# Part of VectorE's work between two chunks of a Mamba and MoE block goes to ScalarE, and the first scan of a chunk moves in among the late expert pairs

## What was changed

Five edits. (1) In the passes that have both experts and a following scan, `d_bu` and the first scan of the next pass move up in VectorE's order, between the steps of the second late pair. (2) ScalarE makes `x_norm_in` for chunks 2 and 3 as x * rstd + shift, with shift = -mean * rstd from one small VectorE operation. (3) ScalarE copies the router's logits out of PSUM for chunks 0 to 3. (4) The tanh of expert pairs 0 and 1 stands ahead of the router's copy and of the quarter's other pieces, and the gate and up product of pair 1 stand one quarter earlier on VectorE. (5) The token weights are scaled in one operation with a broadcast sum in place of four.

```diff
 # ScalarE
+            def norm_apply(c):
+                sca.wait_ge(root_ready, c - 1)
+                sca.wait_ge(piece_ready, (c - 1) * ROUND + KH)
+                for t in range(TT):
+                    last = nc.scalar.activation(x_norm_in[:, t, :], x_tok[c % 3][:, t, :], ACT.Identity,
+                                                bias=shift[:, t:t + 1], scale=rstd[:, TT + t:TT + t + 1])
+                last.then_inc(xn_ready, 1)
...
-                    if moe and i > 0 and (i > 1 or c > 0 or not scan):
+                    if moe and i > 0 and (i > 1 or c > 1 or not scan):
                         pair_tanh(m, (i - 1) * SLOTS + c, c % 2)
...
                     if moe:
+                        if scan and k == 2:
+                            pair_tanh(m, 0, 0)
+                        elif scan and k == SLOTS:
+                            pair_tanh(m, 1, 1)
                         router(m, k)
                         if m >= 1 and k == 0:
                             take_outputs(m - 1)
-                        if scan and k == 2:
-                            pair_tanh(m, 0, 0)
...
-                for j in late[1:3]:
+                for j in late[1:2]:
                     pair_tanh(m, j, j % 2)
                 if p + 1 < CH:
                     sca.wait_ge(dt_ready, (p + 2) * DB)
                     sca.wait_ge(dbu_done[1], (p + 1) * QUARTERS // HALVES + FREE)
                     decay(p + 1, 0, 0, 0)
+                for j in late[2:3]:
+                    pair_tanh(m, j, j % 2)
+                if p + 1 < CH:
                     start_y(p + 1)
...
                 if p == 0:
                     sca.wait_ge(setup_done, 2)
+                if p + 2 < CH:
+                    norm_apply(p + 2)
                 if scan:
                     for k in range(KH):
                         sca.wait_ge(xn2T_ready, p * KH + k + 1)
...
+                if scan:
+                    sca.wait_ge(logits_ready, p + 1)
+                    nc.scalar.activation(logits[:].rearrange("p t e -> p (t e)"), logits_ps[:, 0:TT * (E + 1)],
+                                         ACT.Copy).then_inc(logits_taken, 1)
                 if moe:
                     outputs(m)
 # VectorE
                 norm_root(post_step, post_sync, 0, 2 * TT if p + 2 < CH else TT)
+                if p + 2 < CH:
+                    v.scalar_tensor_tensor(shift[:], mean_var[:, TT:, 0], -1.0, rstd[:, TT:], ALU.mult, ALU.mult) \
+                        .then_inc(root_ready, 1)
                 norm_apply(x_norm, x, 0, xn2_ready)
...
-                    dve.wait_ge(logits_ready, p + 1)
-                    post_step(v.tensor_copy(logits[:].rearrange("p t e -> p (t e)"),
-                                            logits_ps[:, 0:TT * (E + 1)]))
-                    post_sync()
+                    dve.wait_ge(logits_taken, p + 1)
...
-                    for t in range(TT):
-                        last = v.tensor_scalar(w_tok[:, t, 0:E], e_val[:, t, :], e_sum[:, t:t + 1], 0.5,
-                                               ALU.mult, ALU.mult)
-                    last.then_inc(wtok_ready, 1)
+                    v.scalar_tensor_tensor(w_tok[:, :, 0:E], e_val, 0.5, e_sum[:].to_broadcast([P, TT, E]),
+                                           ALU.mult, ALU.mult).then_inc(wtok_ready, 1)
...
                     elif i == 1 and c < 2:
                         unit(p, i, c, 0)
-                        if c == 1:
-                            pair_gate(m, 1, 1)
                         unit(p, i, c, 1)
                         if c == 0:
                             pair_weigh(m, 0, 0, 1)
+                            pair_gate(m, 1, 1)
+                            pair_up(m, 1, 1)
                         inputs(p, i, c + 1)
-                        if c == 1:
-                            pair_up(m, 1, 1)
...
                 for j in late[:1]:
                     late_pair(m, j)
+                early = moe and p + 1 < CH
+                if early:
+                    inputs(p + 1, 0, 0)
                 for j in late[1:2]:
-                    late_pair(m, j)
+                    pair_gate(m, j, j % 2)
+                    pair_up(m, j, j % 2)
+                    if early:
+                        unit(p + 1, 0, 0, 0)
+                    pair_weigh(m, j, j % SLOTS, j // SLOTS + 1)
...
                     for c in range(2):
-                        inputs(p + 1, 0, c)
-                        unit(p + 1, 0, 0, c)
+                        if c > 0 or not early:
+                            inputs(p + 1, 0, c)
+                            unit(p + 1, 0, 0, c)
...
-                if p + 2 < CH:
-                    dve.wait_ge(piece_ready, (p + 1) * ROUND + KH)
-                    norm_apply(x_norm_in, x_tok[(p + 2) % 3], TT, xn_ready)
```

More of the change, by code:

```diff
@@ L105, in adaln_mamba_moe @@
         rstd = sb("rstd", [P, 2 * TT])
+        shift = sb("shift", [P, TT])
         var_eps = sb("var_eps", [P, 2 * TT])
@@ L144, in adaln_mamba_moe @@
         neg_max = sb("neg_max", [P, TT])
-        e_sum = sb("e_sum", [P, TT])
+        e_sum = sb("e_sum", [P, TT, 1])
         w_tok = sb("w_tok", [P, TT, E + 2])
@@ L242, in adaln_mamba_moe @@
         dve_post = sem("dve_post")
+        root_ready = sem("root_ready")
         xn_ready = sem("xn_ready")
@@ L293, in adaln_mamba_moe @@
         logits_ready = sem("logits_ready")
+        logits_taken = sem("logits_taken")
         negmax_ready = sem("negmax_ready")
@@ L1135, in router @@
                     post_sync()
-                    post_step(v.tensor_reduce(e_sum[:], e_val, AX.X, ALU.add))
+                    post_step(v.tensor_reduce(e_sum[:, :, 0], e_val, AX.X, ALU.add))
                     post_sync()
```

## The program it belongs to

```python
h = layernorm(x) * (1 + ca) + sa
u, gate = split(h @ in_proj.T)                       # 512 channels each
u = silu(causal_conv4(u) + conv_b)
dt_r, B, C = split(u @ x_proj.T)                     # 128, 16, 16
dt = softplus(dt_r @ dt_proj.T + dt_b)
state = exp(dt * A) * state + (dt * u) * B           # over time, 16 states a channel
y = (sum_n(state * C) + u * D) * silu(gate)
x = x + ga * (y @ out_proj.T)
h = layernorm(x) * (1 + cb) + sb
W = softmax over the top 8 of h @ gate_w.T           # 64 experts, dense weights
x = x + gb * (sum_e W[e] * (silu(h@g_e) * (h@u_e)) @ d_e + sigmoid(h@s1) * shared(h))
```

## Baseline

| what | value |
|---|---|
| time, median of 3 runs | 1005.14 us (1004.87 to 1005.96) |
| the profiled execution | 1004.17 us, span 1002.4 us |
| TensorE (PE) busy | 947.1 us, 94% |
| VectorE (DVE) busy | 815.8 us, 81% |
| GpSimd (POOL) busy | 640.2 us, 64% |
| ScalarE (ACT) busy | 391.3 us, 39% |
| ScalarE tanh, 128x512, L718 | 132 of 595 ns |
| chain that ended last | PE 74%, DVE 13%, issue 5%, ACT 3%, POOL 3% |

### Profiler output for the unedited kernel

How to read it: one execution, slowest core, us unless ns; L and a number is a source line. 1 busy time by engine, 2 the same in 40 slices (tenths; PEclk the granted TensorE clock), 3 DMA queues, 4 the chain that set the end, 5 groups by cost and what they waited for, 6 DMA issues and landing times.

```text
span 1002.4 us, 9584 instructions
## 1 busy us (share of the span) xinstructions
PE 947.1 (94%) x2418; PEld 431.0 (43%) x2418; DVE 815.8 (81%) x1138; ACT 391.3 (39%) x635; POOL 640.2 (64%) x562
## 2 busy tenths in 40 slices
PE   7979988989999999899999999899999999999997
PEld 4433324434334446343344445344444554444443
DVE  6689998999999879999999979999999654343343
ACT  3556554444445343544444444344444131101111
POOL 2689897798788883998788856999999300000000
PEclk8999999899999999999999999899999999999999
DMA  5212222354445463444445452465554324434441
GB/s 196 82 48 84 63 83 76 111 160 152 127 130 156 147 178 89 147 148 147 140 136 155 148 152 76 139 188 172 181 179 151 125 68 137 126 124 124 131 131 53
DMA packets 84363, 129.31 MB, mean 129 GB/s; under 512 B 11724, under 2 KB 32844, under 8 KB 84180
## 3 DMA queue, kind: packets, MB, share of 16 engines
q1 hardware_dynamic: 84000, 128.15, 41.6%
q10 hardware_dynamic: 308, 0.54, 0.2%
HBM read 125.75 MB, written 2.90 MB: 128 GB/s over the span
## 4 chain that ended last, share of the span: by engine, by line
PE 74%; DVE 13%; issue 5%; ACT 3%; POOL 3%; DMA 0%; DVEq 0%; SPq 0%; ACTq 0%; POOLq 0%
PE bank L1431 20%; PE bank L1420 19%; PE bank L1409 19%; DVE states L1038 5%; PE bank L1471 3%; DVE d_bu L1023 3%; PE bank L1340 2%; POOL prod L505 2%; PE bank L1448 2%; PE bank L1380 2%; PE bank L1305 2%; DVE bank L996 1%; DVE bank L1157 1%; DVE bank L1055 1%; DVE act L1046 1%
## 5 line engine op out<-in xcount | busy, mean ns | idle before, releaser
L505 POOL TENSOR_TENSOR prod<-states,c_repl 128x512 f32<-128x512 f32 x256 | 331.7, 1302 | 94.2 <-DVE states L1038 91.7
L1038 DVE TENSOR_TENSOR_SCAN states<-bank,carry,d_bu 128x512 f32<-128x512 f32 x240 | 304.6, 1279 | 6.5 <-ACT bank L702 3.7
L702 ACT ACTIVATE bank<-dt,a_neg 128x512 f32<-128x512 f32 x256 | 175.9, 690 | 239.6 <-DVE states L1038 239.4
L514 POOL TENSOR_TENSOR y<-y,prod 128x512 f32<-128x512 f32 x192 | 247.4, 1288 | 21.7 <-POOL prod L505 0.9
L1409 PE MATMUL bank<-h_moe,w_gu 128*128 128x512 f32 x512 | 245.1, 601 | 12.5 <-DVE inter L1065 12.4
L1431 PE MATMUL bank<-inter,w_down 128*128 128x512 f32 (+1 forms) x528 | 249.1, 594 | 1.4 <-DVE inter L1065 1.4
L1420 PE MATMUL bank<-h_moe,w_gu 128*128 128x512 f32 x512 | 242.6, 596 | 6.4 <-DVE bank L1055 6.4
L718 ACT ACTIVATE act<-bank 128x512 f32<-128x512 f32 x132 | 78.5, 595 | 260.1 <-PE bank L1409 233.8
L1409 PEld LDWEIGHTS bank<-h_moe,w_gu 128*128 128x128 f32 x512 | 94.8, 191 | 141.1 <-issue 140.6
L1431 PEld LDWEIGHTS bank<-inter,w_down 128*128 128x128 f32 (+1 forms) x528 | 100.2, 191 | 124.7 <-issue 124.3
L1420 PEld LDWEIGHTS bank<-h_moe,w_gu 128*128 128x128 f32 x512 | 97.4, 191 | 130.8 <-issue 119.9
(11 more groups left out here) (148 smaller groups left out, 583.1 us busy)
## 6 DMA issues: line engine op xcount, KB each, us to landing
w_gu<-pair_w SPq DMA_DIRECT2D x132, 256.0 KB, 2.7
w_rep<-w_scratch SPq DMA_DIRECT2D x264, 128.0 KB, 3.1
w_down<-pair_w SPq DMA_DIRECT2D x132, 128.0 KB, 2.6
c_repl<-bc_scratch SPq DMA_DIRECT2D x64, 256.0 KB, 3.8
b_rep<-bc_scratch SPq DMA_DIRECT2D x63, 256.0 KB, 3.8
x_tok<-x_in SPq DMA_DIRECT2D x4, 512.0 KB, 3.6
out_dram<-x_mid SPq DMA_DIRECT2D x4, 512.0 KB, 2.8
w_in<-in_proj SPq DMA_DIRECT2D x1, 1024.0 KB, 5.3
```

The source lines that it names most:

```text
L505: nc.gpsimd.tensor_tensor(prod[:, r, e, :], states[:, hf, d, :], c_repl[:, hf, :], ALU.mult).then_inc(prod_done[hf], 1)
L514: nc.gpsimd.tensor_tensor(y[:, d, :], y[:, d, :], prod[:, r, e, :], ALU.add).then_inc(acc_done, 1)
L702: nc.scalar.activation(da_bank(p, i, c, e)[:], dt[p % 2][:, d, :], ACT.Exp, scale=a_neg[:, d, bass.ds(i * HALVES + c // 2, 1)]).then_inc(d ...
L1038: v.tensor_tensor_scan(states[:, hf, d, :], da_bank(p, i, c, e)[:], d_input[:, e, :], carry[:, d, bass.ds(i * HALVES + hf, 1)], ALU.mult, ...
```

## Timing with the edit

New time over old: 1.0087, so slower.

The changed kernel takes 1012.6 us as the median of 9 runs (1010.45 to 1018.28), the kernel before 1004.87 us in the same set: a ratio of 1.0087, 95% interval 1.0074 to 1.0101. It is slower by 7.7 us. The profiled execution has a span of 1010.3 us against 1002.4 us.

The account below looks back on a forecast made before the run. TensorE was taken to fill most of the span, with VectorE setting the pace for some 100 us behind a seam. Gains of 3.2, 1.0 and 1.0 us in three seams, some 4.5 with small losses, gave 1000.6 us, range 997.5 to 1004.3.

Parts of the forecast that it names:

- VectorE's work did shrink: VectorE's work in the seams: 4.0 us less in the first, 2.5 in the second, 0.9 in the third.
- TensorE's wait for the modulated input in the second seam: Second seam: ScalarE's input norm runs ahead of the modulation that TensorE's logits await, costing TensorE about 1.2 us.
- In the first seam ScalarE's norm costs TensorE nothing: First seam: ScalarE's four pieces of input norm, 1.6 to 2.4 us, hide behind the norm's transposes.
- this term: First seam: net gain of 3.2 us, with 4.0 us of work leaving VectorE.
- a decay behind the norm: Second seam: ScalarE's input norm delays VectorE's next decay, costing 0.7 us.
- The step that failed first: Pair 1's earlier product removes TensorE's 2.44 us wait for VectorE's product, but most of it returns as other waits.
- The step that failed second: Second seam: ScalarE's norm costs TensorE about 1.2 us and VectorE's decay 0.7; the seam still gains 1.0 us.
- the relief of VectorE: Normalised input leaving VectorE: 3.40 us in the first seam and 1.81 in the second, against 0.2 for the shift.
- The early `d_bu` and scan: Between late pairs: fills VectorE idle time but counts as nothing, as VectorE would arrive sooner only to wait.
- The logits copy and one scaling: Each seam: the copy takes 0.42 us off VectorE, the weights about half of 0.86; 0.9 in the third seam.
- Pair 0's tanh ahead of the router's copy: Each seam: the earlier tanh gives perhaps 0.5 us, as the copy of B follows sooner.
- The rival: First three seams: ScalarE's order delays router, transposes and copy of B, 2 us each less relief; 1007.5 us; slower 0.09.

## Looking back

### Why the prediction was wrong

**The outcome.** The forecast was 1000.6 us, and the change made the kernel slower, 1012.6 us against 1004.87. Two parts of it do this, and each does it alone. Moving only pair 1's tanh and product a quarter sooner took the kernel to 1013.03 us against 1004.14; having ScalarE make only the input norm, ahead of the modulation, took it to 1009.78 against 1003.22. With both of these and the early scan put back, the changed kernel took 1005.37 us.

**What was right.** VectorE's work did shrink (815.8 to 813.1 us), one scaling takes 0.42 us for 0.86, and TensorE's wait for the modulated input in the second seam, put at 1.2 us, is 1.44. In the first seam ScalarE's norm costs TensorE nothing, as forecast: that wait is 1.10 us against 1.16. There VectorE even gains a little: before the reordered pair the changed kernel's VectorE is 0.86 us ahead (its `d_bu` at 194.19 us against 195.05), 0.24 of which it was ahead at the norm already. The seam was forecast to gain 3.2 us, so this term was too large as well: most of the time freed turned into waits for ScalarE, 1.62 us for a decay behind the norm (forecast as 0.7 us, and in the second seam alone) and 0.82 us for the logits copy.

**The step that failed first: pair 1's earlier product "removes TensorE's 2.44 us wait but no VectorE work, so most of it returns as other waits".** It was priced at about nothing. Alone it costs 8.9 us. VectorE's order matters as well as its sum: pair 1's operations had filled the time between scans, in which ScalarE makes the next decay. Without them the same operations take 9.63 us in place of 8.55. And TensorE's waits of 2.44 and 0.47 us became one of 4.27 us, behind which four matmuls took 3.75 us instead of 1.96 and the next four 2.69 instead of 1.88. With this move alone, the time from the start of that group to the transposes of the next input was 7.8 us in the second seam (432.62 to 440.40) where it had been 5.2 (428.75 to 433.98). The 1.07 us of VectorE and the 2.55 us of the half clock are all that this kernel lost between the second seam and the third, 3.6 us; another 3.2 us went between the first and the second. Moving the scaling along with the product did not help (1012.23 us): the long wait only passed to the next pair's product.

**The step that failed second: ScalarE's norm costs TensorE "about 1.2 us" in the second seam, and the relief of VectorE outweighs it.** The wait was sized well; what followed it was left out. In the profiled execution with this edit alone, the slowest of six, TensorE waited 1.45 us and then had a granted clock of 0.57 from 400 to 410 us, 1.2 GHz for most of it. Its matmuls there took 4.7 us longer, and the transposes of the token weights behind them started 6.2 us later (417.70 us against 411.46). The relief of VectorE could not answer that: it waited 6.95 us for pair 0's tanh, which ScalarE made behind those transposes. So the cost of this edit is shown by its own run, 6.6 us; how much of it is the half clock in a usual execution is not. The same wait had no slow matmuls behind it in the changed kernel, and the clock also fell at this place in two kernels in which VectorE made the norm.

**Why putting one back is not enough.** The two do not add up: 8.9 and 6.6 us alone, 7.7 together. With pair 1 put back the loss was still 5.1 us, with the norm put back it was 8.8. The second seam of the profiled executions shows where the difference lies. The norm alone lost 6.3 us there, 4.7 of them by slow matmuls, and the pair-1 move alone 3.6. Together they lost 5.4: about 1.2 us behind the norm's wait, 1.1 by VectorE's order and 2.8 by the half clock behind pair 1's wait. The slow matmuls behind the norm's wait are missing there (the group behind the router took 1.98 us). With pair 1 put back they appear, from 400 to 405 us; but with the norm put back both stretches of half clock stand, at 404 and 433 us. So it is not simply that one fall takes the other's place, and why the first one comes and goes is open.

**The smaller terms.** The early `d_bu` and scan were counted as nothing. With them put back the changed kernel took 1010.5 us, and with pair 1 put back already they made no difference (1009.96 against 1009.23), so no cost of theirs is shown. The logits copy and one scaling were to bring 0.9 us a seam; with them alone the kernel took 1004.73 us against 1003.22, ratio 1.0012 (1.0001 to 1.0023), so no gain. Pair 0's tanh ahead of the router's copy was to bring 0.5 us a seam; with it left in as well the time was 1005.37 us, so it shows no gain either. Why these don't help is open.

**The sum.** The terms as stated don't give it. In the first seam 4.0 us of relief and 0.5 for the tanh were counted as 3.2, in the third 0.9 and 0.5 as 1.0, with no loss named for either.

**The rival.** The way to the other side that was named, ScalarE's place in the order holding up router and transposes, at 1007.5 us, is one of the two causes. It got a small chance, 0.09, as it was priced by the delay alone: 2 us in each of three seams, though ScalarE makes the norm in only two of them. From these 6 us it took 3.6 of relief, where the relief was counted as 7.4 elsewhere. The other cause was not among the rivals.

### What to carry to other kernels

Where TensorE is busy 94% of the time, look at each wait that a reordering makes longer or joins from two, and price what the matmuls behind it would take at half clock beside the wait itself: here waits of 4.1 to 4.3 us were followed by slow matmuls every time, 2.6 us longer in all in one trace, and waits of 1.45 us in three traces of five, by up to 4.7 us. When two engines hand work back and forth every few microseconds, as scan and decay do here, the short operations between the links hide the handover, and pulling them out costs time though the sum of the work stays. Before an operation goes to an idle engine, look at what stands behind it there: 2 us ahead of the modulation was a wait of the bottleneck.

### What the runs showed of the hardware that was not expected

- In the five kernels that moved pair 1, TensorE waited 4.11 to 4.27 us in each of the first two seams, and behind all ten waits the next group of four matmuls took 3.31 to 3.75 us for 1.88. Behind a wait of 2.44 us it fell in some executions and not in others: the group behind took 3.47 us in the first seam of the kernel before and 1.98 us in the second.
- With the norm alone moved, the clock fell behind a wait of 1.45 us, in a stretch with narrow matmuls (128x65). It did not in the changed kernel behind the same wait, and with pair 1, the early scan and the norm put back it fell at this place behind a wait of 0.78 us: eight transposes took 1.97 us for 1.09.
- The mean granted clock was 0.981 to 0.993 over 23 executions of the kernel before, 0.977 to 0.986 over 9 of the changed one, 0.975 to 0.980 over 4 with the pair-1 move alone. It goes with the time only roughly: with the early scan put back it was 0.987 at 1009.46 us, and with pair 1, early scan and norm put back 0.977 at 1005.62 us.
- `d_bu` took 3.36 us in the changed kernel where it ran beside GpSimd's product for `dtu`, against 1.22 us for the next one, which still stands behind the third late pair (timelines of VectorE and GpSimd, changed kernel):

```profile
372.68 3.36 DVE L1046 TENSOR_TENSOR d_bu<-dtu,b_rep 128x1024 f32<-128x1024 f32 x1 [0.67 <-POOL dtu L495]
...
384.47 1.22 DVE L1046 TENSOR_TENSOR d_bu<-dtu,b_rep 128x1024 f32<-128x1024 f32 x1
```

```profile
370.29 4.66 POOL L495 TENSOR_TENSOR dtu<-dt,u 128x1024 f32<-128x1024 f32 x2 [1.43 <-ACT dt L698]
```

GpSimd's product ended at 374.95 us, and this `d_bu` 1.09 us later, at 376.04, as if it had begun only then. The Trainium skill (SBUF — State Buffer, "SBUF: two separate sides") says that VectorE and GpSimd share a pair of ports which one instruction holds to its end while the other waits; this trace agrees for an operation with two inputs in SBUF.
